# A pipelined attention and expert layer: the first turns in another order, the dense product's last quarter inside the scatter, the scatter of tile 30 ahead of tile 31's gather

## Chip, core and metric

The kernel runs on one core of a Trainium2 chip. The metric is the device time of one execution in microseconds, the median of several runs. The engines are TensorE (PE, its weight loads PEld), VectorE (DVE), ScalarE (ACT), GpSimd (POOL) and SyncE (SP), which issues the DMAs. Each works through its own list of instructions in order and waits on semaphores for the others.

## What is computed

For 4096 tokens of width 256: a layer norm, cross attention to a short context with a gated residual, a second layer norm, and a mixture of 2048 single-row experts with a gated residual. The second half, cut to what matters here:

```python
h = act(einsum('btd,cd->btc', hidden_states, W_up) + b_up)
h = einsum('btc,pc->btp', h, W_down) + b_down
q = einsum('btp,rp->btr', h, W_q)                 # router
sim = einsum('pbthn,hkpn->pbthk', q, keys)
scores, idx = lax.top_k(sim, 8)                   # two lists of 8 keys per head
sc, pk = lax.top_k(all_scores, 8)                 # the 8 best of 64 sums
de, ue = down_embed[indices], up_embed[indices]
z = act(einsum('btd,bthkd->bthk', h, de) * softmax(sc))
out = einsum('bthk,bthkd->btd', z, ue)
```

## The kernel before

The tokens form 32 tiles of 128. Five stages of five different tiles run in one **turn**: turn i loads tile i (L), does attention for tile i-1 (A), up and down product, dense product and search for tile i-2 (Fw), decodes the expert numbers of tile i-3 (B), and does gather, scatter and output of tile i-4 (Ct). Each engine has a function `turn` that writes its instructions for one turn by hand, so the order in the code is the order on the engine. Turns 2 and 3 (no Ct yet) have orders of their own (`early`); from turn 4 to turn 32 all five stages but the load are there; turns 33 to 35 drain the pipeline.

No expert row is gathered by address. `dense(n)`, n = 0 to 3 (L1157), multiplies the hidden vector with all 2048 down rows, in quarters that go to two alternating PSUM banks; ScalarE's `z_copy(n)` moves each quarter to `z`. GpSimd splits `z` into two lower parts, `zl` and (`rest`, L376) `zll`. `gather(k)`, k = 0 to 3 (L1090), picks the wanted entries by 48 small products each with one-hot rows `hot_rT`. VectorE multiplies these with the one-hot columns `hot_c` (`gathered`, L708), sums, ScalarE takes the tanh (`zt`, L641), VectorE makes the coefficient `u` and spreads it in three bf16 parts over `uc` (`coef_parts`, L729, six instructions). `scatter(k)` (L1111), again 48 small products each, sends `uc` back to expert columns, ScalarE copies to `coef` (`coef_copy`), and L1387 multiplies `coef` with all up rows. `scatter(0)` waits for all three parts of `uc`; `scatter(2)` and `scatter(3)` wait for the `coef_copy` that frees their bank.

The one-hot rows come from the expert numbers `r_h` of a tile: SP writes them to memory, reads them back to all partitions (`hot_rT`), VectorE compares them with the partition number (`hot_T`, L721, two halves), and SP issues two transposing DMAs (L338) that make `hot_r` for the scatter. The gates of the slots (`gates_of_slots`, L764 to L772, semaphore `p_ok`) go through a TensorE transpose (`slots_T`, L1170) and ScalarE (`slots_sm`) to `c_sm`, from which VectorE makes `hot_c` (`columns`, L940). Attention ends in `attended` (oT, L857) on VectorE, then `output` (L1207) on TensorE.

Of the kernel before, what the change touches and what calls it, by code (L numbers as in the profile page):

```python
# [37 lines left out]
def flamingo_layer(nc, x, ctx_512, g_xattn, g_ffn, Wq, Wkv, Wout, W_up, b_up, W_down, b_down, W_r,  # L38
# [10 lines left out]
    with es:  # L49
# [3 lines left out]
        def sem(name):  # L53
# [142 lines left out]
            "uc0 uc1 uc2 w_pe0 w_pe1 w_pe2 w_pe3 w_sb0 w_sb1 w_sb2 w_sb3 out_pe y_ok y_out0 y_out1"  # L196
# [36 lines left out]
        DEPTH = 5  # L233

# [133 lines left out]
        def _(pool):  # L368
# [9 lines left out]
            def turn(L, A, Fw, B, Ct, side):  # L378
                if B and B.t == 1:
                    repeat_top(B)  # L380
                if B and B.t > 0:
                    B.wait("rh_ok")
                    rest(B, side)
                if L:
                    L.wait("eps_ok")
                    nc.gpsimd.tensor_tensor(rstd[:, :], veps[:, :], minus_half[:, :], ALU.pow).then_inc(S["rstd_ok"], 1)  # L386
                if B and B.t == 0:
                    repeat_top(B)
                if A:
                    A.wait("leps_ok")  # L390
                    nc.gpsimd.tensor_tensor(rstdb[:, :], vepsb[:, :], minus_half[:, :], ALU.pow).then_inc(S["lrstd_ok"], 1)
                if Fw:

                    Fw.wait("z_sb3")
                    Fw.free2("g_pe3")
                    Fw.wait("sums_ok")
                    if A:
                        A.wait("xn2_ok")
                    if L:
                        L.wait("xn_ok")  # L400
                    if B and B.t == 0:
# [44 lines left out]
        def _(act):  # L446
            def turn(L, A, Fw, B, Ct, side):
# [143 lines left out]

                def expert_exp(T):
# [36 lines left out]
                if A:  # L629
                    exps(0)  # L630
                    exps(1)
                if Fw:
                    hidden()
# [5 lines left out]
                if Ct:  # L639
                    Ct.wait("zp_ok")  # L640
                    nc.scalar.activation(zt[:, :], zp[:, :], ACT.Tanh, scale=0.5).then_inc(S["zt_ok"], 1)  # L641
# [17 lines left out]
                if Fw and Ct:  # L659
                    z_copy(3)  # L660
                    if B:
                        keep_x1()
                if Ct and Ct.t == 0:
                    expert_exp(B)
                if B and not A:
                    slots_sm()
                if Ct:
                    coef_copy(0)
                    coef_copy(1)
                    coef_copy(2)  # L670
# [4 lines left out]
                if A and B:  # L675
                    slots_sm()
# [14 lines left out]
        def _(dve):  # L691
# [4 lines left out]
            def turn(L, A, Fw, B, Ct, side):  # L696
# [26 lines left out]
                def coef_parts(n):  # L723
# [3 lines left out]
                    for half in range(2):  # L727
                        rows = slice(64 * half, 64 * half + 64)
                        last = nc.vector.tensor_tensor(uc[rows, n, :, C * half:C * half + C].rearrange("s q (c b) -> s q c b", b=2),  # L729
                                                       hot_c[rows, :, :].rearrange("s q (c b) -> s q c b", b=2),  # L730
                                                       u_h[rows, n, :, :].unsqueeze(2).to_broadcast([64, Q, C // 2, 2]), ALU.mult)
                    last.then_inc(S[f"uc{n}"], 1)
# [18 lines left out]

                def best_keys():
                    Fw.wait("sim_sb1")
                    for l in range(2 * RH):
                        last = nc.vector.max(top[:, l, :], sims[:, 1 - side, l, :])
                    last.then_inc(S["top_v"], 1)
# [135 lines left out]
                def early():  # L892
# [24 lines left out]
                    attended()  # L917
                    if B:
                        gates_of_slots()
                    statistics2()  # L920
                    norm2()
                    best_keys()
                    if B:
                        hot_T(0)
                        hot_T(1)
                    best_sums(range(RH))
                    if B:
                        key_numbers(Fw, 1 - side, range(2 * RH))
# [44 lines left out]
                if B and Ct and not A:  # L973
# [12 lines left out]
                if Ct:  # L986
                    Ct.wait("uh2")
                    nc.vector.tensor_tensor(u_h[:, 2, :, :], u_l[:, :].unsqueeze(2).to_broadcast([128, Q, 2]), u_h[:, 1, :, :], ALU.subtract).then_inc(S["uh3"], 1)
                    if B and B.last:
                        hot_T(0)  # L990
                        hot_T(1)
                    coef_parts(0)
                    coef_parts(1)
                    coef_parts(2)
# [51 lines left out]
        def _(pe):  # L1046
# [22 lines left out]
            def turn(L, A, Fw, B, Ct, side):  # L1069
# [24 lines left out]
                def scatter(k):  # L1094

                    if k == 0:
# [266 lines left out]
                if Ct:  # L1363
                    scatter(3)
                if A and (Ct or not Fw):
# [58 lines left out]
```

## Time and profile before

| | us |
|---|---|
| median of 3 runs (lowest, highest) | 1151.59 (1151.01, 1154.07) |
| the profiled execution | 1154.9 |
| its span, first to last instruction | 1153.1 |
| PE busy / DVE / ACT / POOL in the span | 1105.1 / 983.3 / 765.1 / 330.8 |
| share of TensorE in the chain that ended last | 90% |
| mean granted TensorE clock, share of full | 0.984 |

The chain that ended last follows the work back from the last instruction, at each step to what released it. Its name for time in which an engine waited for nothing that the profile shows is "issue". A busy TensorE says little by itself, since matmuls overlap and their ends are modelled; what counts is the step from one start to the next. Most of the span is the same turn again, so one turn read closely stands for 27, and the first turns (up to 120 us) and the last (from 1050 us) are read apart.

### The profile page before, as it was taken

The numbers are of one execution on the slowest core, as the hardware profiler recorded it, in microseconds if no ns is written. First come the engines' busy times: TensorE is split into PE (matmuls) and PEld (weight loads), VectorE is DVE, ScalarE is ACT, GpSimd is POOL, SyncE is SP. The second block draws the span as 40 slices with busy tenths as digits, with TensorE's granted clock in tenths as the row PEclk, the third lists the DMA queues.
The fourth block names the chain that finished last, engine by engine and source line by source line (L and its number), as shares of the span: only waits on it lengthen the run. The fifth ranks groups of instructions, "written<-read, shape, count | busy, mean of one in ns | idle before, by whom it ended". The sixth has DMA issues, their size and how long they took to land.

```text
span 1153.1 us, 48007 instructions
## 1 busy us (share of the span) xinstructions
PE 1105.1 (96%) x19164; PEld 1006.3 (87%) x19164; DVE 983.3 (85%) x4212; ACT 765.1 (66%) x2582; POOL 330.8 (29%) x151
## 2 busy tenths in 40 slices
PE   6988999999999999999999999999999999999868
PEld 4777999899999989999998989988999999999857
DVE  3589988898888889888888988888988888898882
ACT  4774777666777766677766667766668776666411
POOL 4131233323223332322333222333232233322210
PEclk9997999999999999999999999999999999999988
DMA  8053665564556566545656644646644665654590
GB/s 220 25 128 102 160 160 117 131 160 126 120 151 159 111 138 153 124 131 148 159 100 148 147 118 131 160 94 154 153 121 129 153 137 111 160 141 125 129 212 11
DMA packets 304949, 154.53 MB, mean 134 GB/s; under 512 B 282736, under 2 KB 295896, under 8 KB 296536
## 3 DMA queue, kind: packets, MB, share of 16 engines
q1 hardware_dynamic: 304727, 151.47, 54.4%
q8 instruction: 153, 2.51, 0.9%
q14 instruction: 69, 0.56, 0.1%
HBM read 79.62 MB, written 4.72 MB: 73 GB/s over the span
## 4 chain that ended last, share of the span: by engine, by line
PE 90%; DVE 4%; issue 2%; DMA 2%; SPq 1%; ACT 1%; DVEq 0%
PE bank L1387 19%; PE bank L1111 13%; PE bank L1090 12%; PE bank L1124 10%; PE bank L1157 9%; PE bank L1244 5%; PE bank L1165 3%; PE bank L1207 3%; PE bank L1219 3%; PE bank L1145 2%; PE bank L1181 2%; PE bank L1258 2%; PE bank L1234 1%; PE bank L1140 1%; PE bank L1223 1%
## 5 line engine op out<-in xcount | busy, mean ns | idle before, releaser
L1387 PE MATMUL bank<-ue,coef 128*128 128x256 f32 x1024 | 234.9, 384 | 1.4 <-ACT coef L449 1.4
L1387 PEld LDWEIGHTS bank<-ue,coef 128*128 128x128 f32 x1024 | 192.5, 193 | 28.3 <-ACT coef L449 1.6
L386 POOL TENSOR_TENSOR rstd<-veps,minus_half 128x1 f32<-128x1 f32 x32 | 66.1, 2067 | 445.1 <-DVE veps L865 445.1
L376 POOL TENSOR_TENSOR zll<-zl 128x2048 bf16<-128x2048 f32 x32 | 115.2, 3600 | 201.4 <-DVE r_h L843 201.3
L1111 PE MATMUL bank<-uc,hot_r 128*128 128x32 bf16 x5952 | 156.7, 177 | 13.1 <-issue 12.4
L1111 PEld LDWEIGHTS bank<-uc,hot_r 128*128 128x128 bf16 x5952 | 153.1, 96 | 18.0 <-issue 14.7
L1090 PEld LDWEIGHTS bank<-z,hot_rT 128*128 128x128 bf16 x1984 | 151.2, 96 | 14.9 <-issue 14.2
L1090 PE MATMUL bank<-z,hot_rT 128*128 128x32 bf16 x1984 | 156.4, 177 | 4.0 <-DVE picked L708 2.4
L708 DVE TENSOR_TENSOR picked<-bank,hot_c 64x256 f32<-64x256 f32 x256 | 108.1, 422 | 57.9 <-PE bank L1090 46.8
L487 ACT ACTIVATE P<-bank,smax 128x64 f32<-128x64 f32 x512 | 151.8, 350 | 6.7 <-DVE smax L736 5.7
L1090 PE MATMUL bank<-zl,hot_rT 128*128 128x32 bf16 x1984 | 155.9, 176 | 0.0
L1090 PE MATMUL bank<-zll,hot_rT 128*128 128x32 bf16 x1984 | 155.9, 176 | 0.0
L1090 PEld LDWEIGHTS bank<-zl,hot_rT 128*128 128x128 bf16 x1984 | 150.9, 96 | 1.0 <-issue 0.6
L1090 PEld LDWEIGHTS bank<-zll,hot_rT 128*128 128x128 bf16 x1984 | 150.6, 96 | 0.0
L449 ACT ACTIVATE coef<-bank 128x512 f32<-128x512 f32 x128 | 76.3, 597 | 103.4 <-PE bank L1111 103.4
L729 DVE TENSOR_TENSOR uc<-hot_c,u_h 64x1024 bf16<-64x1024 bf16 x192 | 131.6, 685 | 3.4
L1124 PEld LDWEIGHTS bank<-xn2T,WupT 128*128 128x128 f32 x1024 | 121.4, 192 | 13.8 <-issue 12.3
L403 POOL TENSOR_TENSOR zl<-z 128x2048 f32<-128x2048 f32 x32 | 115.2, 3600 | 47.7 <-DVE xn L889 20.7
L1157 PEld LDWEIGHTS bank<-hT,deT 128*128 128x128 f32 x1024 | 122.0, 192 | 7.1 <-issue 0.2
L1124 PE MATMUL bank<-xn2T,WupT 128*128 128x128 f32 x1024 | 127.9, 278 | 0.0
L1157 PE MATMUL bank<-hT,deT 128*128 128x128 f32 x1024 | 125.0, 275 | 0.0
L487 ACT ACTIVATION_READ_ACCUMULATOR P<-bank,smax 128x1 f32 x512 | 124.8, 244 | 0.0
(162 smaller groups left out, 2161.7 us busy)
## 6 DMA issues: line engine op xcount, KB each, us to landing
hot_rT<-expert_rows SPq DMA_DIRECT2D x62, 1024.0 KB, 6.4
xt<-in_x SPq DMA_DIRECT2D x32, 128.0 KB, 2.5
out<-x1k SPq DMA_DIRECT2D x32, 128.0 KB, 2.2
ct<-in_ctx SPq DMA_DIRECT2D x32, 64.0 KB, 2.5
ue<-in_L_ffn_up_embed SPq DMA_DIRECT2D x1, 2048.0 KB, 13.3
z<-in_L_ffn_W_up SPq DMA_DIRECT2D x1, 1024.0 KB, 7.8
expert_rows<-r_h SPq DMA_DIRECT2D x64, 8.0 KB, 1.8
WupT<-expert_rows SPq DMA_DIRECT2D x1, 1024.0 KB, 4.7
```

What stands on the lines that cost most here:

```text
L376: nc.gpsimd.tensor_tensor(zll[:, zs, :, :], zl[:, zs, :, :], top_half(zl[:, zs, :, :]), ALU.subtract).then_inc(S["zll_ok"], 1)
L386: nc.gpsimd.tensor_tensor(rstd[:, :], veps[:, :], minus_half[:, :], ALU.pow).then_inc(S["rstd_ok"], 1)
L403: nc.gpsimd.tensor_tensor(zl[:, 1 - side, :, :], z[:, 1 - side, :, :], top_half(z[:, 1 - side, :, :]), ALU.subtract).then_inc(S["zl_ok"], 1)
L449: nc.scalar.activation(dst, src, ACT.Copy, scale=scale).then_inc(S[done], 1)
L487: last = nc.scalar.activation(P[:, h, :], bS[half][:, SEQ * n:SEQ * n + SEQ], ACT.Exp, bias=smax[:, h:h + 1], accum_out=rsum[:, h:h + 1])
L708: last = nc.vector.tensor_tensor(picked[rows, k % 2, :, :], (late_gather_banks if Ct.late else gather_banks)[k][rows, :].rearrange("s (q h ...
L729: last = nc.vector.tensor_tensor(uc[rows, n, :, C * half:C * half + C].rearrange("s q (c b) -> s q c b", b=2), hot_c[rows, :, :].rearrange ...
L1090: last = mm(bank[:, 32 * (q - 16 * k):32 * (q - 16 * k) + 32], (last_rT_parts if T.last else hot_rT_parts)[k // 2][:, q % (Q // 2), :], pa ...
L1111: last = mm(bank[:, 32 * (q - 16 * k):32 * (q - 16 * k) + 32], (last_r_parts if Ct.last else hot_r_parts)[k // 2][:, q % (Q // 2), :], uc[ ...
L1124: last = mm(bank[:, 128 * m:128 * m + 128], WupT[:, k, 128 * c:128 * c + 128], xn2T[:, k, :], start=(k == 0), stop=(k == 1))
L1157: last = mm(bS[n % 2][:, 128 * m:128 * m + 128], deT[:, R * c:R * c + R], hT[:, :], start=True, stop=True)
L1387: last = mm(bG0[:, 0:DM], coef[:, c, :, :].rearrange("r h q -> r (h q)"), ue[:, c, :], start=(c == 0), stop=(c == C - 1))
```

## The change

Five things change, and no arithmetic.

- **Turns 4 to 32, TensorE and ScalarE.** `dense(3)` moves from ahead of `scatter(0)` to between `scatter(1)` and `scatter(2)`; ScalarE's `z_copy(3)` moves from ahead of the coefficient copies to between the second and the third.
- **Turn 3, VectorE.** The gates come ahead of oT; half of the key search stands ahead of the norm; the searches stand ahead of and between the two halves of `hot_T`, no longer behind both.
- **Turn 4.** ScalarE's tanh comes ahead of the hidden vector's copy; GpSimd's `zll` of tile 1 waits for the gates (`p_ok`), no longer for the expert numbers (`rh_ok`).
- **Turns 33 to 35, VectorE.** `uc` is written in two halves of the slots, twelve instructions of half the size; `scatter(0)` waits for the first halves (new semaphores `uc_first`), `scatter(2)` for the rest.
- **Turn 34.** Tile 30's `uc` and scatter come ahead of tile 31's gates, `hot_T`, transpose and gather.

```diff
# GpSimd
                 if B and B.t > 0:
-                    B.wait("rh_ok")
+                    B.wait("p_ok" if B.t == 1 else "rh_ok")
                     rest(B, side)
...
# ScalarE
+                if Ct and Ct.t == 0:
+                    tanh_of_values()
                 if Fw:
                     hidden()
...
-                if Fw and Ct:
+                if Fw and Ct and not A:
                     z_copy(3)
-                    if B:
-                        keep_x1()
+                if Fw and Ct and B:
+                    keep_x1()
...
-                if B and not A:
+                if B and not A and not B.last:
                     slots_sm()
                 if Ct:
                     coef_copy(0)
                     coef_copy(1)
+                if Fw and Ct and A:
+                    z_copy(3)
+                if Ct:
                     coef_copy(2)
...
-                if A and B:
+                if A and B or B and B.last:
                     slots_sm()
...
# VectorE, early
-                    attended()
                     if B:
                         gates_of_slots()
+                    attended()
                     statistics2()
-                    norm2()
-                    best_keys()
+                    if B:
+                        top_keys(0)
+                        norm2()
+                        best_keys_and_sums()
...
+                    best_sums(range(RH))
                     if B:
                         hot_T(0)
+                        key_numbers(Fw, 1 - side, range(2 * RH))
                         hot_T(1)
...
# VectorE, turns 33 to 35
-                if B and Ct and not A:
+                if B and Ct and not A and not B.last:
                     gates_of_slots()
...
+                    if A:
+                        for n in range(3):
+                            coef_parts(n)
+                    else:
+                        for n in range(3):
+                            coef_parts(n, slice(0, Q // 2), "uc_first")
+                        for n in range(3):
+                            coef_parts(n, slice(Q // 2, Q))
                     if B and B.last:
+                        gates_of_slots()
                         hot_T(0)
                         hot_T(1)
-                    coef_parts(0)
-                    coef_parts(1)
-                    coef_parts(2)
...
# TensorE, scatter(k)
-                    if k == 0:
+                    if k == 0 and not A:
+                        for n in range(3):
+                            pe.wait_ge(S[f"uc_first{n}"], Ct.t - LATE + 1)
+                    if k == (0 if A else 2):
                         for n in range(3):
                             Ct.wait(f"uc{n}")
...
-                if Fw and Ct:
+                if Fw and Ct and not A:
                     dense(3)
-                if B and Ct and not A:
+                if B and Ct and not A and not B.last:
                     slots_T()
-                if B and B.last:
-                    for k in range(4):
-                        gather(B, side, k)
                 if Ct:
                     scatter(0)
                     scatter(1)
+                if Fw and Ct and A:
+                    dense(3)
+                if Ct:
                     scatter(2)
-                if Ct:
                     scatter(3)
+                if B and B.last:
+                    slots_T()
+                    for k in range(4):
+                        gather(B, side, k)
```

What this makes of the engines' lists, at three places. First TensorE in a middle turn before (`uc` is the coefficient parts, `deT` the down rows):

```order
L1165 MATMUL bank<-simW,hT 128x360 x2
L1157 MATMUL bank<-hT,deT 128x128 x8
L1111 MATMUL bank<-uc,hot_r 128x32 x192
L1207 MATMUL bank<-WoT,oT 128x256 x2
L1170 MATMUL bank<-ident,sm_in 128x128
```

TensorE at the same place now (the line numbers are those of the changed file):

```order
L1196 MATMUL bank<-simW,hT 128x360 x2
L1188 MATMUL bank<-hT,deT 128x128 x4
L1142 MATMUL bank<-uc,hot_r 128x32 x96
L1188 MATMUL bank<-hT,deT 128x128 x4
L1142 MATMUL bank<-uc,hot_r 128x32 x96
L1238 MATMUL bank<-WoT,oT 128x256 x2
L1201 MATMUL bank<-ident,sm_in 128x128
```

One quarter of the dense product now stands after the first half of the scatter instead of ahead of it.

VectorE in turn 3 before, from the gates on:

```order
L857 TENSOR_TENSOR oT<-bank,rT 128x256
L764 TENSOR_REDUCE exs<-ex 128x8
...
L889 TENSOR_SCALAR xn<-x,mvb,rstdb 128x256
L755 MAX top<-sims 128x8 x16
L758 TENSOR_TENSOR sums<-top 128x512
L721 TENSOR_SCALAR hot_rT<-hot_rT,p_iota 128x4096 x2
L778 MAX best<-sums 128x8 x8
L785 MAX_INDEX topi<-top,sims 128x8 x16
L940 TENSOR_TENSOR hot_c<-c_sm,col_iota 128x1024
```

VectorE at the same place now:

```order
L790 TENSOR_TENSOR sm_in<-ex,exr 128x64
L875 TENSOR_TENSOR oT<-bank,rT 128x256
...
L765 MAX top<-sims 128x8 x8
L907 TENSOR_SCALAR xn<-x,mvb,rstdb 128x256
L765 MAX top<-sims 128x8 x8
L776 TENSOR_TENSOR sums<-top 128x512
L796 MAX best<-sums 128x8 x8
L731 TENSOR_SCALAR hot_rT<-hot_rT,p_iota 128x4096
L803 MAX_INDEX topi<-top,sims 128x8 x16
L731 TENSOR_SCALAR hot_rT<-hot_rT,p_iota 128x4096
L962 TENSOR_TENSOR hot_c<-c_sm,col_iota 128x1024
```

The two searches (`best`, `topi`) moved from between `hot_T` and `hot_c` to ahead of the halves of `hot_T`.

VectorE in turn 34 before (`WupT` and `deT` hold tile 31's one-hot rows there):

```order
L988 TENSOR_TENSOR u_h<-u_l,u_h 128x128
L721 TENSOR_SCALAR WupT<-WupT,p_iota 128x4096
L721 TENSOR_SCALAR deT<-deT,p_iota 128x4096
L729 TENSOR_TENSOR uc<-hot_c,u_h 64x64x16 x6
L940 TENSOR_TENSOR hot_c<-c_sm,col_iota 128x1024
```

VectorE at the same place now:

```order
L1010 TENSOR_TENSOR u_h<-u_l,u_h 128x128
L739 TENSOR_TENSOR uc<-hot_c,u_h 64x32x16 x12
L782 TENSOR_REDUCE exs<-ex 128x8
...
L731 TENSOR_SCALAR WupT<-WupT,p_iota 128x4096
L731 TENSOR_SCALAR deT<-deT,p_iota 128x4096
L962 TENSOR_TENSOR hot_c<-c_sm,col_iota 128x1024
```

Tile 30's `uc`, in twelve pieces, moved ahead of tile 31's gates and one-hot rows.

## Rows read from the trace of the kernel before

**Rows 1.** Chain in order of time: start us, us, what; second up product of four turns.

```profile
156.77 1.98 PE bank L1124 x16
...
869.50 1.98 PE bank L1124 x16
...
903.09 1.98 PE bank L1124 x16
...
1038.58 1.98 PE bank L1124 x16
```

**Rows 2.** Timeline of PE, turns 5 and 26: start us, us, engine, line, operation.

```profile
138.02 1.95 PE L1157 MATMUL bank<-hT,deT 128*128 128x128 f32 x16
139.81 0.20 PE L1111 MATMUL bank<-uc,hot_r 128*128 128x32 bf16 x2
...
850.64 1.95 PE L1157 MATMUL bank<-hT,deT 128*128 128x128 f32 x16
852.54 0.23 PE L1111 MATMUL bank<-uc,hot_r 128*128 128x32 bf16 x3
```

**Rows 3.** Timeline of DVE, turns 26 and 33; idle before and its releaser in brackets.

```profile
840.44 1.29 DVE L736 TENSOR_REDUCE smax<-bank 128x8 f32<-128x512 f32 x2 [0.46 <-PE bank L1145]
...
848.12 4.22 DVE L729 TENSOR_TENSOR uc<-hot_c,u_h 64x1024 bf16<-64x1024 bf16 x6
...
1082.56 4.21 DVE L729 TENSOR_TENSOR uc<-hot_c,u_h 64x1024 bf16<-64x1024 bf16 x6
```

**Rows 4.** Chain in order of time: two stalls inside a scatter, and turn 33's scatter.

```profile
684.94 0.81 issue
...
751.42 1.02 issue
...
1086.98 5.18 PE bank L1111 x192
```

**Rows 5.** Stretches behind these two stalls: us, busy times (instructions), granted clock, DMA.

```profile
685.80:689.20 3.40, 3.40 (x43) 3.07 (x43) 2.71 (x7) 1.57 (x5) 1.42 (x2) 1.00 0.46 81
...
754.10:757.50 3.40, 3.40 (x47) 2.86 (x44) 1.61 (x3) 1.22 (x3) 1.27 (x1) 0.51 0.34 65
```

**Rows 6.** Timeline of PE, DVE and POOL in turns 3 and 4.

```profile
78.72 1.29 DVE L721 TENSOR_SCALAR hot_rT<-hot_rT,p_iota 128x4096 bf16<-128x4096 bf16 x1 [2.10 <-DMA hot_rT<-expert_rows]
...
81.34 1.13 PE L1145 MATMUL bank<-k_diag,qT 64*64 64x256 f32 x16
...
85.40 1.29 DVE L736 TENSOR_REDUCE smax<-bank 128x8 f32<-128x512 f32 x2
...
92.98 0.23 DVE L978 SCALAR_TENSOR_TENSOR u<-zt,zp 128x64 f32<-128x64 f32 x1 [1.32 <-ACT zt L641]
...
104.23 3.60 POOL L376 TENSOR_TENSOR zll<-zl 128x2048 bf16<-128x2048 f32 x1 [18.92 <-DVE r_h L843]
...
104.43 3.45 DVE L769 CAST sm_in<-rc_i 128x64 f32<-128x64 uint32 x1
...
108.52 2.07 PE L1207 MATMUL bank<-WoT,oT 128*128 128x256 f32 x4 [4.16 <-DVE oT L857]
```

**Rows 7.** Chain in order of time: hot_c in turn 3, three quarters of a gather.

```profile
83.82 0.60 DVE hot_c L940
...
840.39 3.71 PE bank L1090 x144
```

**Rows 8.** Turn 34: timeline of DVE, then chain; last, durations (ns) of line L830.

```profile
1108.44 0.22 DVE L978 SCALAR_TENSOR_TENSOR u<-zt,zp 128x64 f32<-128x64 f32 x1
...
1114.48 4.21 DVE L729 TENSOR_TENSOR uc<-hot_c,u_h 64x1024 bf16<-64x1024 bf16 x6
...
1123.30 2.40 issue
...
1128.14 9.56 PE bank L1387 x32
...
L830 DVE TENSOR_TENSOR eq<-eq x32: 424/425/426, 66.2 to 1099.9; 128x512 bf16<-128x512 bf16 x32
```

More of the change, by code:

```diff
@@ L195, in flamingo_layer @@
             "rows_in0 rows_in1 hotrT0 hotrT1 hotr_in0 hotr_in1 hotc g_pe0 g_pe1 g_pe2 g_pe3 gm0 gm1 gm2 gm3 zs0 zs1 zs2 zs3 zp_ok zt_ok u_ok uh1 uh2 uh3 ul_ok "
-            "uc0 uc1 uc2 w_pe0 w_pe1 w_pe2 w_pe3 w_sb0 w_sb1 w_sb2 w_sb3 out_pe y_ok y_out0 y_out1"
+            "uc0 uc1 uc2 uc_first0 uc_first1 uc_first2 w_pe0 w_pe1 w_pe2 w_pe3 w_sb0 w_sb1 w_sb2 w_sb3 out_pe y_ok y_out0 y_out1"
         ).split()}
@@ L233, in flamingo_layer @@
         DEPTH = 5
+        LATE = TILES - 3
         def one_turn(eng, turn, i):
@@ L590, in repeat_top, with tanh_of_values @@
                     copy(top_rep[:, :, :, :], topi[:, :, :].rearrange("p l a -> p a l").unsqueeze(3).to_broadcast([128, K8, 2 * RH, K8]), "rep_ok")
+                def tanh_of_values():
+                    Ct.wait("zp_ok")
+                    nc.scalar.activation(zt[:, :], zp[:, :], ACT.Tanh, scale=0.5).then_inc(S["zt_ok"], 1)
                 def expert_exp(T):
@@ L638, in turn @@
                     similarities(1)
-                if Ct:
-                    Ct.wait("zp_ok")
-                    nc.scalar.activation(zt[:, :], zp[:, :], ACT.Tanh, scale=0.5).then_inc(S["zt_ok"], 1)
+                if Ct and Ct.t > 0:
+                    tanh_of_values()
                 if A:
@@ L721, in hot_T, with coef_parts @@
                     nc.vector.tensor_scalar(rT, rT, p_iota[:, 0:1], None, ALU.is_equal).then_inc(S[f"hotrT{part}"], 1)
-                def coef_parts(n):
+                def coef_parts(n, qs=slice(0, Q), done="uc"):
                     Ct.wait(f"uh{n + 1}")
@@ L728, in coef_parts @@
                         rows = slice(64 * half, 64 * half + 64)
[L729 to L732, printed above, removed]
+                        last = nc.vector.tensor_tensor(uc[rows, n, qs, C * half:C * half + C].rearrange("s q (c b) -> s q c b", b=2),
+                                                       hot_c[rows, qs, :].rearrange("s q (c b) -> s q c b", b=2),
+                                                       u_h[rows, n, qs, :].unsqueeze(2).to_broadcast([64, qs.stop - qs.start, C // 2, 2]), ALU.mult)
+                    last.then_inc(S[f"{done}{n}"], 1)
                 def scores_max(half):
@@ L750, in up_silu, with top_keys, best_keys_and_sums @@
                                                    up_pre_fill[:, 4 * n:4 * n + 4, :], ALU.add, ALU.mult).then_inc(S[f"act{n}"], 1)
+                def top_keys(half):
+                    Fw.wait(f"sim_sb{half}")
+                    for l in range(RH * half, RH * half + RH):
+                        last = nc.vector.max(top[:, l, :], sims[:, 1 - side, l, :])
+                    if half == 1:
+                        last.then_inc(S["top_v"], 1)
                 def best_keys():
[L753 to L756, printed above, removed]
+                    top_keys(0)
+                    best_keys_and_sums()
+                def best_keys_and_sums():
+                    top_keys(1)
                     Fw.wait("top_v")
@@ L916, in early @@
                         decode_picked(B)
-                    attended()
                     if B:
                         gates_of_slots()
+                    attended()
                     statistics2()
-                    norm2()
-                    best_keys()
+                    if B:
+                        top_keys(0)
+                        norm2()
+                        best_keys_and_sums()
+                    else:
+                        norm2()
+                        best_keys()
+                    best_sums(range(RH))
                     if B:
                         hot_T(0)
+                        key_numbers(Fw, 1 - side, range(2 * RH))
                         hot_T(1)
-                    best_sums(range(RH))
-                    if B:
-                        key_numbers(Fw, 1 - side, range(2 * RH))
                     else:
@@ L988, in turn @@
                     nc.vector.tensor_tensor(u_h[:, 2, :, :], u_l[:, :].unsqueeze(2).to_broadcast([128, Q, 2]), u_h[:, 1, :, :], ALU.subtract).then_inc(S["uh3"], 1)
+                    if A:
+                        for n in range(3):
+                            coef_parts(n)
+                    else:
+                        for n in range(3):
+                            coef_parts(n, slice(0, Q // 2), "uc_first")
+                        for n in range(3):
+                            coef_parts(n, slice(Q // 2, Q))
                     if B and B.last:
+                        gates_of_slots()
                         hot_T(0)
                         hot_T(1)
-                    coef_parts(0)
-                    coef_parts(1)
-                    coef_parts(2)
                 if Ct and Ct.t == 0:
@@ L1361, in turn @@
                     scatter(1)
+                if Fw and Ct and A:
+                    dense(3)
+                if Ct:
                     scatter(2)
-                if Ct:
                     scatter(3)
+                if B and B.last:
+                    slots_T()
+                    for k in range(4):
+                        gather(B, side, k)
                 if A and (Ct or not Fw):
```

## Prediction, written before the changed kernel was run

> **What bounds the kernel now.** I read the chain of waits first. Nearly all of it is TensorE, in the same pieces turn after turn; from one up product to the same product a turn later it takes 33.59 us in a turn without a stall (869.50 to 903.09), and 881.81 us for the 26 turns between 156.77 and 1038.58 [rows 1]. Without stalls these would be 26 x 33.59 = 873.3, so stalls cost 8.5 us in all. That looks like a TensorE bound. The timeline of TensorE, read from start to start, says something finer. The dense product's last eight matmuls (sixteen records) begin at 138.02 in turn 5 and the scatter at 139.81, 1.79 later; in turn 26 they begin at 850.64 and the scatter at 852.54, 1.90 later [rows 2]. So in the regular turn TensorE loses 0.11 us just ahead of the scatter. What it waits for is seen on VectorE: the last part of `uc` ends at 848.12 + 4.22 = 852.34, 0.20 ahead of the scatter [rows 3]. In turn 33, where TensorE sits idle before the scatter, `uc` ends at 1082.56 + 4.21 = 1086.77 and the scatter starts at 1086.98, 0.21 later [rows 3, 4]. The distance is the same, so 0.2 us is the way from VectorE to TensorE, and in the regular turn, too, the scatter starts when `uc` is ready. VectorE itself runs without a pause worth naming from the row maximum of the scores (`smax`, 840.44, after 0.46 of waiting for TensorE's scores) to the end of `uc`, 11.9 us [rows 3]. The turn is therefore a loop of two pieces: TensorE from the scatter to the next scores (21.5 us), then VectorE from the scores to `uc` (12.1 with the hand-over). TensorE's own work between scores and scatter is only just shorter than VectorE's, by 0.11.
>
> **dense(3) inside the scatter.** It leaves the piece in which TensorE is hidden behind VectorE and enters the piece in which nothing hides it. Its price is half of the 1.79 us from start to start in turn 5, 0.89 [rows 2]. In the changed turn TensorE reaches the scatter 0.89 earlier, waits 0.11 + 0.89 = 1.0 us for the same `uc`, and then has 0.89 more to do before the next scores. VectorE's piece contains nothing that got shorter. So each regular turn becomes 33.59 + 0.89 = 34.48. Of the 29 turns concerned, turn 4 has a free place for it, since TensorE waits 4.16 us at its end [rows 6]; 28 x 0.89 = **+24.9 us**. What else the move touches I cost at nothing: `z_copy(3)` on ScalarE now stands behind two coefficient copies and holds back the third by less than the 0.89 that the scatter pauses anyway, and its readers (the next turn's up product, GpSimd's `zl`) come several microseconds later.
>
> **Stalls given back.** They sit inside the scatter as "issue", the longest of the regular turns 1.02 and 0.81 us [rows 4]; TensorE had neither a semaphore nor data to wait for, so I take them for late instructions. A pause of 1.0 us ahead of the scatter and 0.89 us of slow, long matmuls in its middle give late instructions time to arrive. One of these stalls also cost clock: behind the 1.02 us one the granted clock was 0.51 for 3.40 us, about 1.7 us lost, while behind the 0.81 us one it stayed at 1.00 [rows 5]. Bounds are 0 and -8.5; stalls are shorter than the added time, so I take **-6.5**.
>
> **First turns.** In turn 3 `hot_T`'s second half waited 2.10 us for its transfer with both searches queued behind it, and `hot_c` only came at 83.82 [rows 6, 7]. Now the searches fill the wait; the second half of `hot_T` ends about 0.7 later than before, but `hot_c` follows at once, near 80.7, 3.1 earlier. Ahead of it, the gates push oT back by some 0.6, and with it TensorE's whole turn 4: the scores, which ended at 81.34 + 1.13 = 82.5, end near 83.1, so `smax` starts near 83.1 instead of 85.40, a gain of 2.3 [rows 6]. Then the tanh: `u` waited 1.32 us for it, behind the hidden vector's copy [rows 6]; ahead of that copy about 0.2 remain, a gain of 1.1. Then the gates: a cast of 64 numbers per partition took 3.45 us, starting 0.2 after GpSimd's `zll` and ending with it (104.23 + 3.60) [rows 6]. With `zll` behind the gates the cast needs 0.1 to 0.2, a gain of 3.2. That makes 6.6 earlier for oT, all on the path, as TensorE waited 4.16 for oT and VectorE has no pause up to the next scores. But `zll` now runs beside oT, the key maxima and the sums, and TensorE, ahead of VectorE in turn 5, waits twice near 1 us between gathers, which may cost clock. Bounds -7 and -4; I take **-6.5**.
>
> The Trainium skill (GPSIMD Engine Reference, section Key points) says that GpSimd shares its SBUF interfaces with VectorE and contends with VectorE instructions in a two-port mode or with two SBUF inputs. The cast of 3.45 us agrees. By that rule the key sums, with two SBUF inputs, would be held behind the moved `zll` for about 1.6 us, and this term would be -5.
>
> **Last turns.** In turn 33 and 34 `uc` comes in halves. No row shows a piece of 512 bf16 columns of `uc`; the nearest is the 128x512 bf16 product of line L830, 0.42 us [rows 8], so six take 2.6 and twelve 5.1 against 4.21 for the six whole ones. In turn 33 the first scatter half starts 1.6 earlier and the rest of VectorE's turn 0.9 later. In turn 34 `u` came at 1108.44, but `uc` only at 1114.48, since two waits for tile 31's rows lay between [rows 8]. Now `u` comes near 1109.2 (0.9 later from turn 33, the gates' 0.6 gone, but a wait for the tanh in their place), `uc`'s first half runs from 1110.5 to 1113.1, and the scatter of tile 30 starts at 1113.3 instead of 1114.48 + 4.21 + 0.21 = 1118.9. What pays for it: tile 31's gather, which stood in the wait before, now comes after the scatter, 4/3 x 3.71 = 4.9 us [rows 7]. From 1113.3 on, scatter 5.2, transpose 0.2 and gather 4.9 bring the up-row product of tile 30 to 1123.6, against 1128.14 [rows 8]: 4.5 earlier. There had been a stall of 2.40 in the scatter before [rows 8]; if one like it falls into the gather, beside tile 31's transposing DMAs, 2 remain. That product took 9.56 us [rows 8]; if it runs faster without the stall ahead of it, `uc` of tile 31, ready near 1131, is what the last scatter waits for, some 6 earlier than before. Bounds -6 and -2; I take **-3.5**.
>
> **The sum.** 24.9 - 6.5 - 6.5 - 3.5 = **+8.4 us**. On the profiled execution (1154.9, of which 1153.1 is span) that gives 1163.3; the median of the runs is 3.3 lower, so I forecast 1151.6 + 8.4 = **1160 us**, slower by 0.7%. With all terms at their good ends it is 24.9 - 8.5 - 7 - 6 = +3.4 (1155.0), at their bad ends 24.9 - 0 - 4 - 2 = +18.9 (1170.5).
>
> **Rivals.**
> *The ends give it all back.* All three gains come at their good ends, 1155.0, or a little below: inside what a measurement of this kernel can tell from no change, about 0.3% (3.5 us). For it: the stalls are all shorter than the time added. Against: it needs every term at its end. 15%.
> *The move is free (not slower).* If the 0.11 us ahead of the scatter is TensorE's own handling of the waits and not `uc`, or if `uc` is really done 0.9 us before TensorE asks for it, dense(3) only changes place. Then 0 - 6.5 - 6.5 - 3.5 = -16.5, 1135. It decides at one point: whether the scatter still starts 0.2 us after `uc`'s end once dense(3) is gone. For it: turn 5 ran the same instructions without the 0.11. Against: the constant 0.2 us, equal where TensorE was plainly idle. 13%.
> *The clock falls.* A wait of 1.0 us now stands in each of 28 turns, between the 0.81 us that cost no clock and the 1.02 that did [rows 4, 5]. At 1.7 us each, a third of them gives 1160 + 15 = 1175, all of them 1160 + 48 = 1208. Against: the wait borders on the dense product's long matmuls, while the 1.02 us stall lay in the middle of the scatter's short ones. 12%. The Trainium skill (TensorE: Matmul & The Clock Gate, Part 1) has it that the array runs at half clock unless activity keeps the throttle off; by that every added wait is a candidate, and the time would be this rival's.
>
> **How the numbers follow.** My forecast, 1155.0 to 1170.5 around 1160, has 60%. Faster by over 0.3% is the free move: 13%. Within 0.3% is the rival of the ends: 15%. Slower is the rest: 72%. The range runs from 1150, which takes in the ends' rival, to 1176, which takes in the forecast and the milder half of the clock's rival; it leaves out 13% below and about 6% above.
>
> **What would show it.** Right: the turn grows from 33.59 to about 34.5, TensorE idle near 1.0 us ahead of each scatter, the scatter 0.2 after `uc`, few "issue" pieces in the scatter; oT of turn 4 near 101.4 and no cast of 3 us; tile 30's scatter about 28 us after tile 29's, where it was 1118.9 - 1087.0 = 31.9. Wrong: a turn of 33.6 with the scatter starting well after `uc`, or granted clocks of half in the regular turns.

## Result and profile after

| | before | after |
|---|---|---|
| median of 6 runs each, us | 1152.83 | 1164.18 |
| lowest to highest | 1150.67 to 1155.57 | 1161.79 to 1165.50 |
| after : before | | 1.0098 (95%: 1.008 to 1.0116) |
| profiled execution / its span | 1154.9 / 1153.1 | 1161.79 / 1160.1 |
| mean granted clock | 0.984 | 0.996 |

The changed kernel is 11.35 us slower between the medians; +8.4 was forecast. The profiled execution of before is one of its slower ones and that of after its fastest, so the two spans lie only 7.0 apart.

The chain of waits of after, turn 26, in order of time: start us, us, what. It answers to [rows 1] and [rows 2].

```profile
857.63 0.89 PE bank L1188 x8
858.52 0.84 issue
859.37 2.55 PE bank L1142 x96
861.92 0.99 PE bank L1188 x8
862.91 2.39 PE bank L1142 x96
865.30 0.96 PE bank L1238 x4
...
893.09 0.85 issue
893.94 2.55 PE bank L1142 x96
```

From scatter to scatter it is 893.94 - 859.37 = 34.57 us, before 33.59. dense(3) now costs 0.99 in the middle of the scatter, and TensorE stands idle 0.84 ahead of it. The profile calls the idle time "issue", since it found no releaser. The releaser shows on VectorE in the same turn [rows 3]:

```profile
847.27 1.29 DVE L746 TENSOR_REDUCE smax<-bank 128x8 f32<-128x512 f32 x2 [0.46 <-PE bank L1176]
...
854.95 4.21 DVE L739 TENSOR_TENSOR uc<-hot_c,u_h 64x1024 bf16<-64x1024 bf16 x6
```

`uc` ends at 859.16, and the scatter starts 0.21 later, as it did before. In all 28 turns with the moved dense(3) from turn 5 on that distance is 0.21 (0.24 once). VectorE's piece, from `smax` to the end of `uc`, takes 11.9 as before.

Stretches of after: us, busy times and counts of PE, PEld, DVE, ACT, POOL, then granted clock, DMA share and GB/s.

```profile
140.00:1060.00 920.00, 897.29 (x15814) 822.49 (x15813) 805.84 (x3495) 640.81 (x2166) 273.75 (x107) 1.00 0.55 134
1060.00:1160.10 100.10, 84.42 (x1648) 77.42 (x1646) 78.03 (x309) 31.54 (x73) 14.96 (x5) 0.95 0.59 133
```

TensorE is less busy and the clock stays at full (2.4 GHz) through all the regular turns, 28 waits of 0.69 to 1.08 included.

First turns of after (timeline of DVE and POOL, turns 3 and 4; answers to [rows 6]):

```profile
66.54 0.20 DVE L861 CAST r_h<-rc_i 128x64 bf16<-128x64 uint32 x1
...
81.78 1.29 DVE L746 TENSOR_REDUCE smax<-bank 128x8 f32<-128x512 f32 x2 [0.46 <-PE bank L1176]
...
88.20 0.23 DVE L1000 SCALAR_TENSOR_TENSOR u<-zt,zp 128x64 f32<-128x64 f32 x1 [0.16 <-ACT zt L596]
...
99.65 0.15 DVE L787 CAST sm_in<-rc_i 128x64 f32<-128x64 uint32 x1
...
100.02 0.42 DVE L875 TENSOR_TENSOR oT<-bank,rT 128x256 f32<-128x256 f32 x1
...
102.20 2.02 DVE L776 TENSOR_TENSOR sums<-top 128x512 f32<-128x512 f32 x1
...
100.07 3.60 POOL L378 TENSOR_TENSOR zll<-zl 128x2048 bf16<-128x2048 f32 x1 [15.68 <-DVE sm_in L790]
```

The cast takes 0.15 where it took 3.45, the wait for the tanh is 0.16 where it was 1.32. But the sums take 2.02 where they took 0.69 at the same place before (110.21): they start inside `zll`, which ends at 103.67, and end 0.55 behind it.

Last turns of after, chain in order of time (answers to [rows 8]), and the stretch of tile 30's scatter beside that of the up product that follows:

```profile
1126.19 5.37 PE bank L1142 x192
1131.85 3.25 PE bank L1118 x130
1135.11 0.77 issue
1135.88 1.71 PE bank L1118 x62
1137.58 7.00 PE bank L1421 x32
1144.58 4.92 PE bank L1142 x192
```

```profile
1126.20:1131.60 5.40, 5.40 (x193) 5.37 (x194) 5.23 (x12) 1.79 (x4) 0.00 (x0) 0.50 0.01 3
1137.58:1144.58 7.00, 7.00 (x39) 6.08 (x40) 6.18 (x19) 0.26 (x1) 0.00 (x0) 1.00 0.86 148
```

Tile 30's scatter runs at half clock and takes 5.37 for it, 0.1 of which is a pause for the second half of `uc`; in a regular turn before it is 4.95. The up product behind it runs at full clock in 7.00, where before it took 9.56 at a granted clock of 0.74.

### The profile page after: what moved, and what is told of

Read it like the earlier page. It is cut to its first block, busy times and chain, and to the rows that moved or that the text cites. A ratio compares the mean times of both kernels' runs of the same rounds, so it can differ in the third digit from the quotient of the medians.

```text
span 1160.1 us, 48037 instructions
## 1 busy us (share of the span) xinstructions
PE 1099.1 (95%) x19164; PEld 1001.0 (86%) x19164; DVE 987.9 (85%) x4230; ACT 766.3 (66%) x2582; POOL 330.9 (29%) x151
## 4 chain that ended last, share of the span: by engine, by line
PE 88%; DVE 7%; issue 4%; ACT 1%; DMA 0%; SPq 0%; DVEq 0%
PE bank L1421 18%; PE bank L1142 13%; PE bank L1118 12%; PE bank L1155 10%; PE bank L1188 9%; PE bank L1275 5%; PE bank L1196 3%; PE bank L1238 3%; PE bank L1250 3%; PE bank L1212 2%; PE bank L1176 2%; PE bank L1289 2%; PE bank L1265 1%; PE bank L1171 1%; PE bank L1254 1%
## 5 line engine op out<-in xcount | busy, mean ns | idle before, releaser
L1142 PEld LDWEIGHTS bank<-uc,hot_r 128*128 128x128 bf16 x5952 | 156.1, 96 | 38.0 <-issue 37.6
L739 DVE TENSOR_TENSOR uc<-hot_c,u_h 64x1024 bf16<-64x1024 bf16 (+1 forms) x210 | 134.3, 640 | 3.8
L1188 PE MATMUL bank<-hT,deT 128*128 128x128 f32 x1024 | 132.3, 277 | 0.4 <-issue 0.4
## 6 DMA issues: line engine op xcount, KB each, us to landing
ue<-in_L_ffn_up_embed SPq DMA_DIRECT2D x1, 2048.0 KB, 12.1
```

Source lines behind the costliest of these rows:

```text
L739: last = nc.vector.tensor_tensor(uc[rows, n, qs, C * half:C * half + C].rearrange("s q (c b) -> s q c b", b=2), hot_c[rows, qs, :].rearran ...
L1142: last = mm(bank[:, 32 * (q - 16 * k):32 * (q - 16 * k) + 32], (last_r_parts if Ct.last else hot_r_parts)[k // 2][:, q % (Q // 2), :], uc[ ...
L1188: last = mm(bS[n % 2][:, 128 * m:128 * m + 128], deT[:, R * c:R * c + R], hT[:, :], start=True, stop=True)
```

## Experiments

Three numbers are read from each trace. **Stalls**: the time from the scatter of turn 5 to that of turn 32, less 27 times the kernel's turn without a stall (column "turn"). **First turns**: from `r_h` of turn 3 to the first piece of `uc` of turn 5, which leaves differences of start-up out. Kernels with the same code there still differ in it: the three with the first turns of before (before, e4, e9) have 67.4, 67.7 and 66.1. In e9 the transfer of the one-hot rows is awaited for 0.57 in turn 3, in the other two for 2.10 and 2.17. **Last turns**: from the start of turn 32's scatter to the end.

| kernel | turn | stalls | first | last | median us | ratio (95%) |
|---|---|---|---|---|---|---|
| before | 33.59 | 8.5 | 67.4 | 97.9 | 1152.83 | |
| after | 34.57 | 1.1 | 61.6 | 93.0 | 1164.18 | 1.0098 (1.008, 1.0116) |
| e1 dense(3) back | 33.59 | 6.7 | 61.5 | 91.9 | 1137.92 | 0.990 (0.9887, 0.9914) |
| e2 dense(3) only | 34.57 | 0.3 | 67.1 | 98.8 | 1173.33 | 1.0212 (1.0196, 1.0227) |
| e5 halves in all turns | 33.63 | 2.4 | 64.6 | 93.2 | 1141.50 | 0.9933 (0.9918, 0.9947) |
| e6 e1 and halves | 33.63 | 2.5 | 63.3 | 92.4 | 1139.19 | 0.9909 (0.9895, 0.9923) |
| e3 first turns only | 33.59 | 9.0 | 61.5 | 97.2 | 1145.28 | 0.9945 (0.9924, 0.9966) |
| e4 last turns only | 33.59 | 4.5 | 67.7 | 92.8 | 1145.87 | 0.9952 (0.9933, 0.9971) |
| e9 halves of e4 only | 33.59 | 7.9 | 66.1 | 98.3 | 1153.28 | 1.0012 (0.9998, 1.0026) |
| e7 zll only | 33.59 | 7.3 | 64.7 | 97.6 | 1150.19 | 0.9985 (0.9967, 1.0002) |
| e8 turn 3 only | 33.59 | 6.2 | 66.1 | 97.3 | 1149.63 | 0.9986 (0.9969, 1.0003) |
| e10 zll later | 33.59 | 4.2 | 64.4 | 92.9 | 1145.08 | 0.9941 (0.992, 0.9961) |

Ratios are against before on the same chip (1149.99 for e1, e2, e5 and e6; 1152.47 for e3, e4, e9 and e7; 1151.58 for e8 and e10). The stalls of the eight kernels with dense(3) ahead of the scatter and whole `uc` lie between 4.2 and 9.0, mean 6.8.

**e1: dense(3) back.**

```diff
-                if Fw and Ct and not A:
+                if Fw and Ct:
                     dense(3)
...
-                if Fw and Ct and A:
-                    dense(3)
```

> The changed kernel with one part undone: dense(3) and z_copy(3) stand ahead of the scatter again in all turns. Theory A (the move costs its own length in each regular turn; first and last turns are gains): the step from scatter to scatter falls from 34.57 to 33.6 us, TensorE again idles only about 0.1 us ahead of the scatter, and the time falls by about 28 x 0.98 = 27 less 6 to 8 us of stalls that come back, to 1140 to 1145, so 8 to 13 below the kernel before. Theory B (the ends' gains are spent elsewhere, and the regular turns grew for another reason): 1150 to 1164. The first turns and the last turns are the same code as in the changed kernel and should show the same steps within 0.3 us.

1137.92: the regular turn is back at 33.59, the ends keep their gains, stalls come back. Timeline of PE and DVE of e1:

```profile
501.24 1.95 PE L1186 MATMUL bank<-hT,deT 128*128 128x128 f32 x16
503.13 4.95 PE L1140 MATMUL bank<-uc,hot_r 128*128 128x32 bf16 x192
...
498.71 4.21 DVE L737 TENSOR_TENSOR uc<-hot_c,u_h 64x1024 bf16<-64x1024 bf16 x6
```

Theory A holds, and the gain of 12.1 over before lies inside the 8 to 13 expected. This version is faster than both kernels: 1.0% under before, and by the ratios 2.0% under after.

**e2: dense(3) alone.**

```diff
# in the kernel before
-                if Fw and Ct:
+                if Fw and Ct and not A:
                     dense(3)
...
                     scatter(1)
+                if Fw and Ct and A:
+                    dense(3)
+                if Ct:
                     scatter(2)
```

> The kernel before with one part done: dense(3) and z_copy(3) between the scatter's second and third quarter in the regular turns, nothing else. Theory A: regular turn 34.57, time above before by 28 x 0.98 = 27 less 6 to 8 of stalls given back, so +19 to +21, near 1172. Theory B (the growth needs the other parts, for instance the new wait on uc halves): under +5.

1173.33, 23.3 above before on the same chip (1149.99), with the turn of after and almost no stalls. That is above the +19 to +21 expected: 28 x 0.98 = 27.4 less 23.3 leaves 4 for the stalls, where 6 to 8 were counted. Added up, the three parts (e2, and e3 and e4 below) give 23.3 - 7.2 - 6.6 = +9.5 by the medians and 24.4 - 6.3 - 5.5 = +12.6 by the ratios; the whole change measured +11.35, between the two.

**e5: `uc` in halves in every turn, dense(3) left inside the scatter.** This makes the wait ahead of the scatter shorter and leaves the move as it is.

```diff
-                    if A:
-                        for n in range(3):
-                            coef_parts(n)
-                    else:
-                        for n in range(3):
-                            coef_parts(n, slice(0, Q // 2), "uc_first")
+                    for n in range(3):
+                        coef_parts(n, slice(0, Q // 2), "uc_first")
...
-                    if k == 0 and not A:
+                    if k == 0:
...
-                    if k == (0 if A else 2):
+                    if k == 2:
```

> The changed kernel, dense(3) still inside the scatter, but VectorE makes uc in two halves in every turn (12 pieces of 0.42 us instead of 6 of 0.70), and the first half of the scatter waits for the first half alone. Theory A (dense(3) costs because the scatter waits for uc, which does not get ready earlier): the first half is ready 1.6 us earlier, so the wait of 1.0 us ahead of the scatter goes to nothing and TensorE's own work sets the turn: 34.57 - 1.0 = 33.6, time 28 us lower, 1134 to 1142 with some stalls back. Theory C (breaking the scatter in two costs by itself, by bank order, slow switching between product types or ScalarE's order of copies): the turn stays at 34.4 to 34.6 and the time at 1160 to 1165, or goes up by the 1.06 us that VectorE works more in each turn, to 1190.

1141.50, by the ratios (0.9933 and 1.0098) about 19 us under after, not the full 28. Timeline of PE and DVE of e5:

```profile
505.44 1.05 PE L1184 MATMUL bank<-hT,deT 128*128 128x128 f32 x8
506.33 2.56 PE L1138 MATMUL bank<-uc,hot_r 128*128 128x32 bf16 x96
...
502.92 5.26 DVE L739 TENSOR_TENSOR uc<-hot_c,u_h 64x512 bf16<-64x512 bf16 x12
```

The scatter follows dense(2) without a gap and starts 1.85 before `uc` is done. The turn is 33.63, the same as in e6 below, where dense(3) stands ahead of the scatter: once the scatter need not wait for the whole `uc`, the place of dense(3) no longer changes the turn. Theory C falls. Against e1 the first turns lose 3.1 (64.6 against 61.5) and the last 1.3. Of the 3.1, `uc` of turn 4 takes 1.04, a longer wait for the tanh in turn 5 (1.51 against 0.16) 1.35, and 0.78 falls ahead of turn 4's `smax`, where the code is that of e1; why the tanh is late there is not shown.

**e6: both.** Edits of e1 and e5 together.

> dense(3) ahead of the scatter again as in e1_dense_back, and uc in halves in every turn as in e5_halves_all. Theory A: TensorE has no wait ahead of the scatter at all, the remaining 0.11 us of each turn goes (28 x 0.11 = 3) and with it the 0.09 us of switching per turn that e5 has: 33.48 a turn, 3 us under e1_dense_back and 2 to 3 under e5_halves_all, 1134 to 1142. If the 0.11 us is TensorE's own handling of waits and not uc, the time equals that of e1_dense_back.

1139.19: not faster than e1. The 0.1 ahead of the scatter is gone, as expected: from the start of dense(2) to the scatter it is 505.73 - 503.94 = 1.79, where e1 has 1.89. But the scores take 493.63 - 492.17 = 1.46 from their start to the next gather, where e1 needs 1.31. Timeline of PE and ACT of e6:

```profile
492.17 0.66 PE L1165 MATMUL bank<-causal,ident_h 64*64 64x512 bf16 x4
492.44 1.26 PE L1170 MATMUL bank<-k_diag,qT 64*64 64x256 f32 x16
493.63 0.19 PE L1112 MATMUL bank<-z,hot_rT 128*128 128x32 bf16 x1
...
485.50 1.06 ACT L451 ACTIVATE top_rep<-topi 128x1024 bf16<-128x1024 uint32 x1 [0.96 <-DVE topi L801]
...
491.14 1.24 ACT L458 ACTIVATE up_act<-bank,bup_sb 128x128 f32<-128x128 f32 x4
```

So 0.10 was won ahead of the scatter and 0.15 lost at the scores. Behind their first two matmuls they wait for ScalarE's up activation (`up_act`), which ends at 491.14 + 1.24 = 492.38; they go on 0.05 later, the same distance as in e1. ScalarE in turn works without a pause from `top_rep` on, its copy of the searched key numbers `topi`, and `top_rep` waits 0.96 for VectorE; in e1 it waits for nothing in any regular turn. VectorE, which works 1.05 longer on `uc`, thus holds the scores by way of ScalarE. The first turns are 1.8 longer as well. The expectation of 3 us missed this second meeting point.

**e3 and e4: the ends alone.** The edits are those of the diff ahead, e3 with turns 3 and 4, e4 with turns 33 to 35.

> The kernel before with the first turns' part done alone (searches between the two halves of hot_T and gates ahead of oT in turn 3, tanh ahead of the hidden vector's copy in turn 4, zll behind the gates in turn 4). Theory A (my term, -6.5, less what the sums lose beside zll): the last sums of tile 2 take 2.0 instead of 0.7 us, and the steps from r_h of turn 3 to the scatter of turn 5 are 5.5 to 6 us shorter; time 5 to 7 below before, ratio 0.994 to 0.996. Theory B (given back in the first regular turn by a TensorE that is behind): under 2.

> The kernel before with the last turns' part done alone (uc in halves in turns 33 to 35; in turn 34 tile 31's gates, transpose and gather behind tile 30's scatter). Theory A (the changed kernel's trace): 5.8 us, ratio 0.995. Theory B (my forecast: a stall as in before falls into the gather): 3.5. From tile 29's scatter to tile 30's 28 us instead of 31.9.

e3: -6.3 us by the ratio; 67.4 becomes 61.5. e4: -5.5; 97.9 becomes 92.8. e3 is as theory A has it. In e4 the interval of the ratio (-3.3 to -7.7) holds both theories; the 5.1 in the last turns speak for A.

**e9: halves in the last turns, order of before.**

```diff
# in e4: back to the order of before, halves kept
+                    if B and B.last:
+                        hot_T(0)
+                        hot_T(1)
...
                         for n in range(3):
                             coef_parts(n, slice(0, Q // 2), "uc_first")
```

The gates, the transpose and the gather of tile 31 go back ahead of the scatter with it.

> As e4_tail_only, but turn 34 keeps the order of before (tile 31's gates, slots, gather and hot_T ahead of tile 30's scatter), so that only the halves of uc in turns 33, 34 and 35 are left. Theory A (the halves take 1.6 us from the wait ahead of the scatter in each of the three turns, less 0.9 for the rest of VectorE's turn): 2 to 4 us, the rest of the 5.8 is the order. Theory B (all of the gain is the order; what the halves win ahead of a scatter TensorE waits for later): under 1.

No gain at all: 1.0012. Chain of e9 in turn 34:

```profile
1110.66 5.19 PE bank L1109 x192
1115.86 0.10 PE bank L1133 x4
1115.95 2.44 issue
1118.39 3.57 PE bank L1133 x127
1121.96 2.46 issue
1124.42 1.82 PE bank L1133 x61
```

With the old order tile 31's gather stands ahead of the scatter, and the scatter goes by the gather's end, not by the first half of `uc`; two stalls of 2.4 lie in the scatter. So the halves alone gain nothing. What the order would give with whole `uc` was not run, so it is not shown whether the halves add anything to it.

**e7: only `zll` behind the gates.**

```diff
# in the kernel before
-                    B.wait("rh_ok")
+                    B.wait("p_ok" if B.t == 1 else "rh_ok")
```

> The kernel before with one line done: in turn 4 GpSimd's zll waits for p_ok instead of rh_ok. The cast of 3.45 us falls to 0.15 to 0.2, the sums of tile 2 rise from 0.69 to 2.0. Theory A (the price has moved from one VectorE instruction to another on the same path): the scatter of turn 5 comes 2.0 earlier, not 3.2. Theory B (the wait for zll was only partly on the path): less than 1.

The cast falls to 0.15, the sums rise (timeline of DVE of e7):

```profile
103.13 0.15 DVE L783 CAST sm_in<-rc_i 128x64 f32<-128x64 uint32 x1
...
105.67 2.03 DVE L772 TENSOR_TENSOR sums<-top 128x512 f32<-128x512 f32 x1
```

The first turns gain 67.4 - 64.7 = 2.7 (1.4 if the 66.1 of e9, whose first turns are unchanged, is taken). From `u` of turn 4 on, which leaves the wait for the transfer of turn 3 out, they take 39.84 instead of 41.85 (e9) to 42.44 (e4): a gain of 2.0 to 2.6. Theory A holds: the 3.2 that I counted for the cast was never to be had whole. The total, 0.9985, does not tell the gain from nothing.

**e8: only turn 3's order.**

```diff
# in the kernel before
-                    if B:
-                        hot_T(0)
-                        hot_T(1)
                     best_sums(range(RH))
                     if B:
+                        hot_T(0)
                         key_numbers(Fw, 1 - side, range(2 * RH))
+                        hot_T(1)
...
```

The gates ahead of oT and the split key maxima are part of it.

> The kernel before with turn 3's order alone (searches between the halves of hot_T, gates ahead of oT, key maxima split). Theory A (the gains of the first turns stand each for itself): hot_c and smax of turn 4 about 2.3 to 3.6 us earlier, and u and the scatter of turn 5 with them, 2.3. Theory B (u waited 1.32 us for the tanh behind the hidden vector's copy, which goes by TensorE): smax comes earlier, but u does not, its wait for the tanh grows to about 3.6, and the scatter of turn 5 comes no earlier; the gain is had only with the tanh moved.

Timeline of DVE of e8:

```profile
67.74 0.20 DVE L857 CAST r_h<-rc_i 128x64 bf16<-128x64 uint32 x1
...
83.78 1.29 DVE L742 TENSOR_REDUCE smax<-bank 128x8 f32<-128x512 f32 x2 [0.46 <-PE bank L1162]
...
92.00 0.22 DVE L996 SCALAR_TENSOR_TENSOR u<-zt,zp 128x64 f32<-128x64 f32 x1 [1.97 <-ACT zt L596]
```

`u` comes 24.26 after `r_h`. In the five kernels whose turn 3 is unchanged it comes 24.24 (e2) to 25.27 (e4) after, and in e9 24.26 as here. `smax` comes 16.04 after `r_h`, there 16.50 (e9) to 17.58 (e4), so 0.5 to 1.5 earlier; the wait for the tanh takes up part or all of that, 1.97 against 0.71 to 1.49. So `u` gains 0 to 1.0, less than `smax`: turn 3's order needs the moved tanh for its gain, as theory B says. With one trace of each kernel the size stays open, and 0.9986 does not tell the total from nothing. The wait is shorter than the 3.6 expected, since `smax` came less than the 2.3 earlier.

**e10: `zll` still later.**

```diff
# in e1, GpSimd, ahead of zl and behind the second pow
+                if B and B.t == 1:
+                    Fw.wait("sums_ok")
+                    rest(B, side)
```

> As e1_dense_back (dense(3) ahead of the scatter, both ends changed), and in turn 4 zll stands behind the second pow of GpSimd and waits for the sums of tile 2, so that it runs beside the searches instead of beside oT and the sums. Theory A (VectorE's sums are held by zll, and VectorE's turn 4 is the path): sums 0.69 instead of 2.02, the scatter of turn 5 1.3 earlier, time 1.3 under e1_dense_back, ratio 0.988 to 0.990. Theory B (zll holds another VectorE instruction wherever it lies, or zl behind it comes too late): no gain, or up to 1 slower.

A loss, larger than theory B has it: the first turns take 64.4 instead of 61.5, and the ratio is 0.9941 where e1 has 0.990. Timeline of DVE, POOL and PE of e10:

```profile
103.53 0.69 DVE L777 TENSOR_TENSOR sums<-top 128x512 f32<-128x512 f32 x1
...
107.04 3.68 DVE L908 TENSOR_SCALAR xn<-x,mvb,rstdb 128x256 f32<-128x256 f32 x1
...
106.97 3.60 POOL L378 TENSOR_TENSOR zll<-zl 128x2048 bf16<-128x2048 f32 x1
...
110.78 0.44 PE L1231 MATMUL bank<-ident,xn 128*128 128x128 f32 x2 [2.52 <-DVE xn L908]
```

The sums are free again, but `zll` now starts 0.07 ahead of the norm (`xn`), which takes 3.68 instead of 0.41, and TensorE waits 2.52 for that, where in e1 it waited 0.58.

## Why the prediction came out as it did

- **What bounds the turn: right.** The loop of scatter to scores on TensorE and scores to `uc` on VectorE was the whole argument, and e1, e2 and e5 show it from three sides. The "move is free" rival was to be decided by whether the scatter still starts 0.2 after `uc`; it does, in every turn. e5 shows the condition under which that rival would have won. The rival of the ends needed 21.5 of gains against 24.9; the gains came to about 17, and dense(3) cost more.
- **dense(3): right sign and mechanism, too small.** The step "28 x 0.89 = +24.9" took half of the 1.79 for dense(2) and dense(3) together [rows 2]. In the middle of the scatter one quarter takes 0.98: the scatter's chain is 865.30 - 859.37 = 5.93 long with it, 4.95 without (e1). So it is 28 x 0.98 = +27.4, and these 2.5 are the largest part of the miss between +8.4 and +11.35.
- **Stalls: right in size.** Forecast -6.5. From a mean of 6.8 to 1.1 and 0.3 is about -6, from the profiled before's 8.5 it is -7.4. They vanish where TensorE waits ahead of the scatter (after, e2) and stay where it does not; with `uc` in halves they are 2.4 without any wait. That late instructions cause them, as I wrote, has strong support in the traces. Counted in the order of TensorE's instructions (matmuls, weight loads and waits), all 85 pauses of over 0.15 us inside a gather or a scatter between 140 and 1060 us, in the ten kernels that have any, stand at the same place of a period of 256. In before the stalls at 614.77, 684.94 and 751.42 come behind 20417, 22977 and 25281 instructions, 10 x 256 and 9 x 256 apart; the two of 2.4 in e9's turn 34 stand there too. A turn has 1220 instructions, no multiple of 256, and the pauses fall on different matmuls of it, so it is not the work that repeats there; instructions that arrive in blocks of 256 would do it. That a wait of 0.85 ahead of the scatter gives a block time to arrive remains argued.
- **First turns: right in size, one piece missed.** Forecast -6.5; -5.8 from `r_h` on in the two profiles, -6.3 by e3. Piece by piece, before and after: `r_h` to `smax` 17.48 and 15.24 (2.24, forecast 2.3; that it came so close is in part luck, as the other kernels give 16.50 to 17.58 without the change and 15.22 to 16.04 with it); `smax` to `u` 7.58 and 6.42 (1.16, forecast 1.1); `u` to oT 15.06 and 11.82 (3.24, forecast 3.2); oT to `uc` of turn 5 27.29 and 28.15, a loss of 0.86 that the sum had at nothing. The step that failed is "zll now runs beside oT, the key maxima and the sums", costed at no time: the sums lose 1.33. By its rule the Trainium skill (GPSIMD Engine Reference, section Key points) has the two SBUF inputs of the sums meet `zll`; the trace agrees, 2.02 against 0.69. And e8 indicates that the pieces, which were added up one by one, are not separate: turn 3's needs the tanh's. The feared loss of clock did not come: from 85 to 112 us the granted clock was 0.76 before and 1.00 after.
- **Last turns: mechanism right, too small.** Forecast -3.5, measured -5.8 in the profile (93.02 less the 0.98 of dense(3), against 97.88) and -5.5 in e4. The scatter of tile 30 came 27.97 after tile 29's; I had said about 28. The up product behind it starts 3.4 earlier than before (72.9 and 69.6 after turn 32's scatter, with the 0.98 taken off). What failed is the term "if it runs faster", a condition without a price in the sum: it took 7.00 instead of 9.56. The low clock fell on the scatter, which minds it little, instead of on the long products.
- **The clock's rival fell.** 28 waits of 0.69 to 1.08 us cost no clock, 1.00 in all regular turns, and 28 more in e2 none either. The Trainium skill (TensorE: Matmul & The Clock Gate, Part 1) has activity hold the clock at full, and by that each wait was a candidate; in this trace none cost any. The reason that I gave, that a wait beside long matmuls is harmless and a stall among short ones is not, agrees with this but is not shown. Stalls in the middle of a scatter behave differently from one trace to the next: 1.02 us was followed by half clock in before (751.42) and e3 (745.43), not in e8 (748.27); 0.82 in e1 (606.63), not in before (614.77, a stall that [rows 4] leave out), e3 (609.07) and e7 (610.51); 1.24 in e9 (174.68) cost none. So neither the length of a stall nor its place in the scatter settles it. The stretch of e1 behind its 0.82:

```profile
610.00:614.00 4.00, 4.00 (x13) 3.11 (x12) 2.64 (x11) 1.46 (x5) 1.06 (x2) 0.59 0.83 155
```

Together: +27.4 - 6 - 5.8 - 5.5 = +10.1, near the measured +11.35. 1160 stands 4.2 under the 1164.18: 3.0 from the sum, 1.2 because before itself measured 1152.83 instead of 1151.59. That the forecast missed by no more than that owes something to luck: dense(3) and the gain of the last turns were each taken too small by 2 to 2.5, and these two misses cancel for the most part.

## What to carry to other kernels

Where two engines hand work back and forth, find for each piece which engine ends last in it, and move work only into a piece in which its engine is waiting; a busy share does not tell the pieces apart, but a constant distance between one engine's end and the other's start does. Moving work out of a hidden piece costs its whole length, here 27 us for a quarter of a product. Before moving a long GpSimd operation off one VectorE instruction, list all that VectorE issues while it runs, as the next one may be held in its place.

## What the hardware showed that I had not expected

- `zll` on GpSimd (3.60 us) holds some VectorE instructions to its end and leaves others alone. Held: a cast of 64 numbers (3.45), the sums with two SBUF inputs (2.02, started in its middle), a tensor-scalar of 256 fp32 columns (3.68 instead of 0.41). Not held: the sixteen maxima beside it (0.19 to 0.20 each in after, as elsewhere) and `picked`, whose first input is in PSUM: in after 68 of its 256 start while GpSimd makes `zl` or `zll`, and none takes over 0.43, as elsewhere. (oT proves nothing here: it started 0.05 ahead of `zll`.) The Trainium skill (SBUF — State Buffer, section Who interferes with whom) says of VectorE in a two-port mode that the first to issue takes the shared ports for its whole instruction and the other blocks; the cast and the tensor-scalar agree, as they end 0.05 and 0.15 behind a `zll` that had started first.
- At half clock the scatter's short products took 5.37 us for a whole scatter, against 4.95 at full; the up product's long ones took 9.56 at 0.74 against 7.00 at 1.00. A low clock costs by what runs in it.
